# Padding rows, weight splits and weight loads in a fused attention and expert kernel: copies from DRAM in expert turns 6 to 9, one quarter split a slot by ScalarE and VectorE, staged loads on SyncE alone

## The chip, the cores and the metric

The kernel is one program on one core of a Trainium2 chip. The metric is the device time of one execution in microseconds (us). The core has five engines that run their own instruction lists and wait for one another on semaphores: TensorE (PE, its weight loads PEld), VectorE (DVE), ScalarE (ACT), GpSimd (POOL) and SyncE (SP). SP, ACT and POOL can start DMAs. In the profile, SPq, ACTq and so on are instructions of an engine's sequencer, such as register loads and DMA issues.

## What is computed

There are 8 sequences of 512 rows with 256 features, and two residual layers. The first is attention with 16 heads, whose values are modulated by a small gate and mixed with a field. The second is a mixture of 8 experts, of which each row uses the best two:

```python
x = x + attention(x, cond)                        # 16 heads, head size 16
gate_w = softmax(rmsnorm(x) @ wg + bias)          # 8 experts
cw = the two largest of gate_w, the others zero
h1 = relu(x @ W1[e] + b1[e])                      # 256 -> 512
h2 = relu(h1 @ W2[e] + b2[e])                     # 512 -> 512
x = x + sum over e of cw[e] * (h2 @ W3[e] + b3[e])  # 512 -> 256
```

Products are formed from float16 pairs: a number is split into a high half (its float16 value) and a low half (what is left), and a product is made of three matmuls.

## The kernel before

**The attention part** goes over the 8 sequences ("batches") in 16 slots each. Slot s of batch b is number 16 b + s, and FINAL is slot 0 of the last batch; "slot 4" below is FINAL + 4. In a slot, PE makes four score tiles with queries as rows (`b_tile`, L756), whose exponentials ACT takes (`exps`, L1074), and four score tiles of a slot six later (`a_tile`, L745), whose row maxima DVE takes (`reduce_head`, L1188). `pv` (L769) multiplies the exponentials of the slot before with the values. `PLAN` names further products by slot: among them `vs` in slot 7 (L886), the sum of a batch's values, whose input `vpart` POOL makes in `sum_values` at its slot 6, and `mt` (L890), the transposed maxima, which waits for `split_maxima` (L1192) on DVE. There are no more `a_tile`s from slot 10 of the last batch on.

**Routing.** After each batch, DVE and POOL choose the experts of its rows, and POOL scatters each row twice into `xs`, a DRAM table with a region for each expert (`scatter`, L611). A row of `xs` has 272 words: 256 of x, 8 of expert weight, and the row's number (`DEST`). Tiles of 256 rows of one expert are then worked off in 39 turns. Which tile comes when is in two tables: an early one, made in the last batch from batches 0 to 5, and a late one, made in turns 10 to 12. Rows behind the end of an expert's region must be padding (zeros, with the number of a dummy row of the output), so that a partly filled tile is harmless. SP writes them with `fill` (L433): eight DMAs of 768 rows each (816 KB) into `xs`, at each expert's end after batch 6, and one of 256 rows before slot 0 of the first batch. Their source is `pads`, a piece of the SBUF tensor `hl_both`, whose place the low halves of the hidden activations, `hl`, take later. POOL therefore waits for all of `filled` ahead of its first `take_hidden`.

**Weights.** An expert's weights (2 MB in float32) are loaded in two halves into `raw[:, 0]` and `raw[:, 1]` and split in quarters of 128x1024 into float16 high and low parts in the `arena`, by rank (the order in which experts are used). Ranks 0 to 3 are loaded by SP (`load_rank`, L422), whose waits hold a half back until the half of the rank before it has been split. Rank 0 is split by POOL in slots 3 to 6 (`split_first`, three operations for a quarter), ranks 1 and 2 by ACT (L1097) and DVE (L1445) in slots 8 to 15, one quarter a slot (`split_quarter`), ranks 3 to 7 in turns 0 to 4, two quarters within each `take_hidden`. The halves of ranks 4 to 7 are loaded by ACT (`load_half`, L1088).

**The expert turns.** PE's turn i (`body`) does `hidden(0, i + 1)`, the first product of the next tile (24 matmuls, L938); `turn(i + 2)`, which transposes the tile after it out of `x_tile` (4 operations, L912); `hidden(1, i)`, the second product (48 matmuls, L938); and `final(i - 1)`, the third one of the tile before (24 matmuls, L952). ACT evicts with ReLU (L1111), DVE makes high halves (L1411), POOL low halves (`hl`, L626). DVE's `take_final` weighs the result with the row's expert weight (L1420, L1427), POOL adds it to the output with two indirect DMAs (`scatter_result`, L633). DVE writes the next result only when those have landed (`y_out`).

There is one buffer `x_tile`. In SP's turn i the order is:

```python
sp.wait_ge(tile_turned, i + 2)     # PE has emptied x_tile
load_tile(i + 2)                   # L426, 256 KB
after(sp, y_done, i - 1)
load_tag(i, par)                   # L430: expert weights and row numbers
# turn 0 only: wait for the eviction of ("ot", 3), then load b3, 1 MB
# turn 5 only: keep_rows(B - 1), 512 KB
```

SP runs one turn ahead of PE: `load_tile(i + 2)` follows PE's `turn(i + 1)`, and PE needs its data for `turn(i + 2)`, one turn later. Turns 0 to 14 are written out, the others run in a loop. SP's turn 14 starts with a wait for the late table and for all scatters of rows.

Of the kernel before, what the change touches and what calls it, by code (L numbers as in the profile page):

```python
# [7 lines left out]
P = 128  # L8
# [65 lines left out]
    "dest": [P, T // P], "pad_dest": [P, PADS],  # L74
# [5 lines left out]
                "we2", "be2", "ln_g", "ln_b", "pad_dest", "dest", "upto")  # L80
# [68 lines left out]
FIRST_SPLIT_AT = {FINAL + 3 + c: c for c in range(4)}  # L149
SPLIT_AT = {FINAL + 8 + n: (1 + n // 4, n % 4) for n in range(4 * (AHEAD - 1))}  # L150
# [49 lines left out]
def model(nc, ctx, dram, sb, banks, xs, parts_dram, out):  # L200
# [17 lines left out]
    hl_both = sb("hl", [P, 2, 2, MT, TS], F16)  # L218
    hl = [hl_both[:, i, :, :, :] for i in range(2)]
# [28 lines left out]
    pads = carve(hl_both[:, :, :, :, :].rearrange("p w r m n -> p (w r m n)").bitcast(F32), 0, [P, PADS, ROW])  # L248
# [39 lines left out]
    dest = sb("dest_rows", [P, T // P], I32)  # L288
# [31 lines left out]
    cleared, ones_set, bank_cleared, fields_set = sem("cleared"), sem("ones_set"), sem("bank_cleared"), sem("fields_set")  # L320
# [27 lines left out]
    split_hi, split_lo, first_split, first_link = sem("split_hi"), sem("split_lo"), sem("first_split"), sem("first_link")  # L348
# [21 lines left out]
    def lows_before(rank, half):  # L370
        return 4 * (rank - 2) + 2 * half + 2
# [7 lines left out]
    def _(sp):  # L379
# [60 lines left out]
        for s in range(FIRST, LAST):  # L440
# [15 lines left out]
            if s == -1:  # L456
                sp.wait_ge(fields_set, 1)
                sp.dma_start(xs[NX * CAP:NX * CAP + TS, :].rearrange("(p r) n -> p r n", r=TS // P),
                             pads[:, 0:TS // P, :]).then_inc(filled, 16)
# [8 lines left out]
            if s == FINAL + 6:  # L468
                load_rank(1, 0)
            if s == FINAL + 8:  # L470
# [3 lines left out]
            if s == FINAL + 9:  # L474
                load_rank(1, 1)
            if s == FINAL + 11:
                load_rank(2, 0)
            if s == FINAL + 12:
                sp.wait_ge(ends_set, 1)
                for e in range(NX):  # L480
                    fill(sp.value_load(iend[0:1, e:e + 1], min_val=0, max_val=NX * CAP - S - TS))
            if s == FINAL + 13:
                load_rank(2, 1)
            if s == FINAL + 14:
                sp.wait_ge(tile_turned, 1)
                load_tile(1)
            if s == FINAL + 15:
                load_rank(3, 0)
        load_rank(3, 1)

        def body(i, par, nth):
# [26 lines left out]
    def _(pool):  # L518
# [64 lines left out]
        def weigh_rows(b):  # L583
# [7 lines left out]
            nc.gpsimd.tensor_copy(rows[:, :, DEST].bitcast(I32), dest[:, b * TT:(b + 1) * TT])  # L591
# [21 lines left out]

        def split_first(c):
            pool.wait_ge(raw_in[c // 2], 16)
            hi_part, lo_part = (arena[:, 0, n, c * QUARTER:(c + 1) * QUARTER] for n in range(2))
            nc.gpsimd.tensor_scalar(raw_quarter(c), raw_quarter(c), WSCALE, None, ALU.mult).then_inc(first_link, 1)
            pool.wait_ge(first_link, 2 * c + 1)
            nc.gpsimd.tensor_copy(hi_part, raw_quarter(c)).then_inc(first_link, 1)
            pool.wait_ge(first_link, 2 * c + 2)  # L620
# [993 lines left out]
```

## Time and profile before

| | |
|---|---|
| median of 3 runs | 1119.99 us (1118.44 to 1122.88) |
| profiled execution | 1116.14 us, of which the span from first to last instruction is 1114.2 us |
| mean granted TensorE clock | 0.917 |
| busy share of the span | PE 86%, DVE 67%, POOL 57%, PEld 52%, ACT 49% |
| chain of work that ended last | PE 68%, DVE 9%, POOL 7%, issue 5%, ACT 5%, DMA 3%, SP's queue 2% |

The engines' shares are means over stages with different limits. The attention part fills the span up to about 610 us, the expert turns the rest. The chain of waits is followed back from the last instruction, at each step to what released it.

### The profile page before, as it was taken

The page shows a single profiled execution, that of the slowest core. Times are in us where ns is not written, and L with a number is a line of the kernel's source. Part 1 is how long each engine was busy: PE and PEld are TensorE (multiplying, and loading weights), DVE is VectorE, ACT ScalarE, POOL GpSimd, SP SyncE. Part 2 cuts the span into 40 slices and gives each one's busy share as a digit, 9 for nine tenths or more (in the row PEclk, how much of TensorE's full clock was granted, in tenths as well). Part 3 has the DMA queues.
Part 4 walks back from the last instruction along what each step waited for, and adds up shares of the span by engine and source line. Part 5 has one row for each costly group of instructions (what it writes and reads, how often), then busy time and mean ns, then how long its engine had stood idle before and what let it go on. Part 6 is the DMA issues. An engine that isn't in the chain of part 4 may idle for free.

```text
span 1114.2 us, 24390 instructions
## 1 busy us (share of the span) xinstructions
PE 960.4 (86%) x7142; PEld 579.1 (52%) x7143; DVE 750.4 (67%) x1543; ACT 543.9 (49%) x1125; POOL 633.0 (57%) x752
## 2 busy tenths in 40 slices
PE   2689998898988989798847469999959999999993
PEld 1332332333333233232312258888848989899892
DVE  6468888696887878789853359767725655655562
ACT  2127776665866668575645345533313333333330
POOL 3323345455453455534394237887958787787874
PEclk9669999998998999899887589999979999999997
DMA  4716160532615135260236547433323233332322
GB/s 147 114 48 96 39 110 11 115 74 79 115 64 73 58 98 77 78 97 32 86 123 259 193 154 212 104 50 62 59 41 59 41 56 48 49 57 41 58 39 29
DMA packets 77567, 93.10 MB, mean 84 GB/s; under 512 B 18968, under 2 KB 69168, under 8 KB 75312
## 3 DMA queue, kind: packets, MB, share of 16 engines
q1 hardware_dynamic: 59792, 63.71, 24.8%
q0 software_dynamic: 14304, 19.15, 10.5%
q10 hardware_dynamic: 3392, 9.23, 2.5%
q8 instruction: 44, 0.72, 0.3%
q14 instruction: 35, 0.29, 0.1%
HBM read 53.25 MB, written 38.68 MB: 83 GB/s over the span
## 4 chain that ended last, share of the span: by engine, by line
PE 68%; DVE 9%; POOL 7%; issue 5%; ACT 5%; DMA 3%; SPq 2%; another core or an unknown queue 1%; ACTq 0%; DVEq 0%; POOLq 0%
PE bank L938 24%; PE bank L769 9%; PE bank L823 9%; PE bank L952 8%; PE bank L756 7%; PE bank L745 3%; ACT arena L1074 3%; DVE mx L1188 3%; POOL hl L626 2%; POOL out L633 2%; PE bank L829 2%; PE bank L897 2%; PE bank L912 2%; DMA raw<-in_we 1%
## 5 line engine op out<-in xcount | busy, mean ns | idle before, releaser
L1188 DVE TENSOR_REDUCE mx<-bank 128x1 f32<-128x512 f32 x512 | 327.5, 683 | 80.8 <-PE bank L745 54.4
L1074 ACT ACTIVATE arena<-bank 128x512 f32<-128x512 f32 x512 | 278.0, 597 | 96.1 <-PE bank L756 86.3
L626 POOL TENSOR_TENSOR hl<-hf,hh 128x256 f16<-128x256 f32 x316 | 239.2, 1125 | 113.5 <-DVE y_dest L1428 65.1
L1111 ACT ACTIVATE hf<-bank,w_b 128x256 f32<-128x256 f32 x316 | 132.1, 470 | 265.7 <-PE bank L938 255.6
L1411 DVE CAST hh<-hf 128x256 f16<-128x256 f32 x316 | 157.4, 519 | 114.6 <-ACT hf L1111 107.6
L756 PE MATMUL bank<-arena 49*128 49x512 f16 x512 | 174.6, 410 | 42.2 <-ACT arena L1074 25.7
L938 PE MATMUL bank<-hh,arena 128*128 128x256 f16 x1248 | 209.6, 275 | 0.0
L745 PE MATMUL bank<-arena 48*128 48x512 f16 x512 | 175.6, 409 | 17.6 <-DVE mx L1188 17.6
L938 PE MATMUL bank<-hl,arena 128*128 128x256 f16 x624 | 171.3, 275 | 0.0
L769 PE MATMUL bank<-arena 128*17 128x512 f32 x1024 | 146.4, 646 | 0.0
L756 PEld LDWEIGHTS bank<-arena 49*128 49x128 f16 x512 | 37.7, 95 | 200.2 <-ACT arena L1074 150.8
L633 POOL DMA_INDIRECT out<-y,y_dest x78 | 123.6, 1585 | 22.2 <-issue 17.5
L938 PEld LDWEIGHTS bank<-hh,arena 128*128 x1248 | 123.1, 99 | 15.1
L938 PE MATMUL bank<-x_parts,arena 128*128 128x256 f16 x960 | 112.7, 275 | 4.7 <-DVE arena L1445 3.0
L952 PE MATMUL bank<-arena,hh 128*128 x624 | 104.4, 273 | 1.6 <-DVE y L1420 1.2
L938 PEld LDWEIGHTS bank<-x_parts,arena 128*128 x960 | 94.4, 99 | 18.4 <-issue 6.8
L823 PE MATMUL bank<-arena,raw 128*128 128x512 f16 x288 | 82.2, 431 | 19.5 <-DVE raw L1398 19.5
L952 PE MATMUL bank<-arena,hl 128*128 x312 | 85.0, 273 | 0.0
L611 POOL DMA_INDIRECT xs<-rows,slot x64 | 62.9, 982 | 19.9 <-issue 17.1
L952 PEld LDWEIGHTS bank<-arena,hh 128*128 128x128 f16 x624 | 61.0, 98 | 9.3 <-issue 2.2
L938 PEld LDWEIGHTS bank<-hl,arena 128*128 x624 | 61.6, 99 | 7.6
L527 POOL CAST arena<-arena 128x512 f16<-128x512 f32 x32 | 20.0, 624 | 77.7 <-ACT arena L1031 77.7
(223 smaller groups left out, 1090.7 us busy)
## 6 DMA issues: line engine op xcount, KB each, us to landing
arena<-parts_dram SPq DMA_DIRECT2D x96, 128.0 KB, 7.0
x_tile<-xs SPq DMA_DIRECT2D x41, 256.0 KB
parts_dram<-arena SPq DMA_DIRECT2D x16, 512.0 KB
raw<-in_we SPq DMA_DIRECT2D x8, 1024.0 KB
raw<-in_we ACTq DMA_DIRECT2D x8, 1024.0 KB
xs<-hl SPq DMA_DIRECT2D x8, 816.0 KB
arena<-in_xT SPq DMA_DIRECT2D x8, 512.0 KB, 4.6
arena<-in_x SPq DMA_DIRECT2D x8, 512.0 KB, 6.1
```

The costliest lines, as they stand in the source:

```text
L626: nc.gpsimd.tensor_tensor(hl[which][:, par, m, :], hf[which][:, par, m, :], hh[which][:, par, m, :], ALU.subtract).then_inc(lo[which], 1)
L633: pool.indirect_dma_start(out=out, out_offset=bass.IndirectOffsetOnAxis(ap=y_dest[:, s:s + 1], axis=0), in_=y[:, s, :], in_offset=None, co ...
L745: nc.tensor.matmul(a_bank[no % A_RING][:, :], q[r, par, h // 2, at * P:(at + 1) * P], k[r, par, h // 2, :], start=True, stop=True).then_in ...
L756: nc.tensor.matmul(b_bank[no % B_RING][:, :], k[r, par, h // 2, at * P:(at + 1) * P], q[r, par, h // 2, :], start=True, stop=True).then_in ...
L769: last = nc.tensor.matmul(pv_bank[HW * h:HW * h + SUM + 1, :], v[:, par, jt, g * G + h, :], pr[:, jt, h, :], start=(jt == 0), stop=(jt == ...
L823: done = nc.tensor.matmul(out_ap, a, c, start=(first and n == 0), stop=(last and n == 2), skip_group_check=True)
L938: last = nc.tensor.matmul(out, weights(name, part, e, k, c), a, start=(k == 0 and n == 0), stop=(k == K - 1 and n == 2), skip_group_check= ...
L952: last = nc.tensor.matmul(y_bank[:, s * E:(s + 1) * E], a, weights("w3", part, e, k, slice(0, E)), start=(k == 0 and n == 0), stop=(k == M ...
L1074: nc.scalar.activation(pr[:, s % TT, n, :], b_bank[no % B_RING][:, :], ACT.Exp, scale=SCALE).then_inc(b_read, 1)
L1111: nc.scalar.activation(hf[which][:, par, m, :], layer[which][m // 2][:, m % 2 * TS:(m % 2 + 1) * TS], ACT.Relu, bias=bias[which][:, bass.d ...
L1188: V.tensor_reduce(mx[:, g % 2, s % TT, c:c + 1], a_bank[no % A_RING][:, :], X, ALU.max).then_inc(a_read, 1)
L1411: nc.vector.tensor_copy(hh[which][:, par, m, :], hf[which][:, par, m, :]).then_inc(hi[which], 1)
```

## The change

1. `pads` becomes an input in DRAM, and `fill` copies from DRAM to DRAM. The SBUF piece, its memset and the conversion of its row numbers go; `hl` becomes two plain tensors; row numbers are kept as float32 and converted when they are used. The eight fills move from SP's slot 12 into SP's turns 6 to 9, two in each, behind `load_tag`. POOL's wait for `filled` moves from ahead of its first `take_hidden` to turn 10, ahead of the first `scatter` of the last batch.
2. `split_first` goes. Rank 0 is split like the others by ACT and DVE, so that slots 4 to 15 each hold one quarter of ranks 0, 1 and 2. SP's loads of ranks 1 to 3 move to slots 6, 8, 10, 12 and 14, and the last to behind the slots, as before.
3. ACT's `load_half` goes. SP loads ranks 4 to 7 in its turns 0 to 3: the first half behind `load_tile`, the second at the turn's end, each behind a wait for the splits that empty its half of `raw`.

In the diff below, the three functions `body` are SP's, POOL's (its two lines on turn 10) and ACT's, in this order.

```diff
-FIRST_SPLIT_AT = {FINAL + 3 + c: c for c in range(4)}
-SPLIT_AT = {FINAL + 8 + n: (1 + n // 4, n % 4) for n in range(4 * (AHEAD - 1))}
+RANK_AT = {FINAL + 6 + 2 * n: (1 + n // 2, n % 2) for n in range(2 * AHEAD - 1)}
+SPLIT_AT = {FINAL + 4 + n: (n // 4, n % 4) for n in range(4 * AHEAD)}
...
     def lows_before(rank, half):
-        return 4 * (rank - 2) + 2 * half + 2
+        return 4 * (rank - 1) + 2 * half + 2
...
         def load_rank(rank, half):
-            if rank == 1:
-                sp.wait_ge(first_split, 2 * half + 2)
-            elif rank > 1:
+            if rank > 0:
                 sp.wait_ge(split_lo, lows_before(rank, half))
...
-            sp.dma_start(xs[bass.ds(end, S + TS), :].rearrange("(p r) n -> p r n", r=PADS), pads[:, :, :])\
+            sp.dma_start(xs[bass.ds(end, S + TS), :].rearrange("(p r) n -> p r n", r=PADS), dram["pads"])\
...
-            if s == FINAL + 12:
-                sp.wait_ge(ends_set, 1)
-                for e in range(NX):
-                    fill(sp.value_load(iend[0:1, e:e + 1], min_val=0, max_val=NX * CAP - S - TS))
...
         def body(i, par, nth):
...
             load_tile(i + 2)
+            r = split_rank(i)
+            if r is not None and r + 1 < NX:
+                load_rank(r + 1, 0)
             if not (isinstance(i, int) and i < 1):
                 after(sp, y_done, i - 1)
                 load_tag(i, par)
...
                 sp.dma_start(b3[:, :, :], dram["b3"]).then_inc(b3_in, 16)
+            if r is not None and r + 1 < NX:
+                load_rank(r + 1, 1)
             if isinstance(i, int) and i == 5:
                 keep_rows(B - 1)
+            if isinstance(i, int) and 6 <= i < 10:
+                sp.wait_ge(ends_set, 1)
+                for e in range(2 * (i - 6), 2 * (i - 5)):
+                    fill(sp.value_load(iend[0:1, e:e + 1], min_val=0, max_val=NX * CAP - S - TS))
...
-            if s in FIRST_SPLIT_AT:
-                split_first(FIRST_SPLIT_AT[s])
-
-        pool.wait_ge(filled, 16 * (NX + 1))
+
         take_hidden(0, 0, 0)
...
             elif now == 10:
                 targets(B - 1)
+                pool.wait_ge(filled, 16 * (NX + 1))
                 scatter(0, 2)
...
         def body(i, par, nth):
-            if r is not None and r > AHEAD:
-                load_half(r, 1)
             take_hidden(0, i + 1, 1 - par, r)
...
             take_hidden(1, i, par, r)
-            if r is not None and r + 1 < NX:
-                load_half(r + 1, 0)
```

## Rows read from the trace of the kernel before

**Rows 1.** Busy time by stretch: PE, PEld, DVE, ACT, POOL, granted clock, DMA.

```profile
547.80:563.30 15.50, 12.22 (x82) 4.39 (x80) 14.12 (x25) 10.73 (x25) 11.75 (x6) 1.00 0.32 129
563.30:573.30 10.00, 1.82 (x6) 0.64 (x6) 0.42 (x1) 0.00 (x0) 9.60 (x7) 0.59 0.78 238
573.30:583.70 10.40, 7.51 (x44) 1.52 (x42) 8.06 (x14) 7.80 (x14) 9.01 (x10) 0.90 0.29 101
603.90:622.00 18.10, 4.11 (x34) 2.49 (x34) 0.00 (x0) 0.01 (x1) 5.97 (x7) 0.75 1.01 378
...
657.00:664.50 7.50, 7.50 (x54) 6.13 (x54) 1.92 (x4) 2.38 (x4) 1.48 (x3) 0.76 0.14 37
```

**Rows 2.** Timeline of slots 2 to 10 of the last batch (start, duration, work).

```profile
542.13 0.17 DVE L1192 TENSOR_SCALAR mxp<-mx 128x16 f16<-128x16 f32 x1
...
555.21 2.08 DVE L1192 TENSOR_SCALAR mxp<-mx 128x16 f16<-128x16 f32 x1
...
571.48 1.22 PE L886 MATMUL bank<-hh,x_parts 128*128 128x256 f32 x2 [10.01 <-POOL hh L557]
...
578.15 1.22 DVE L1445 SCALAR_TENSOR_TENSOR arena<-raw,arena 128x1024 f16<-128x1024 f32 x1 [1.01 <-ACT arena L1097]
...
583.74 1.23 DVE L1192 TENSOR_SCALAR mxp<-mx 128x16 f16<-128x16 f32 x1
```

**Rows 3.** Timeline from slot 15 of the last batch into turn 0.

```profile
607.33 0.39 PE L756 MATMUL bank<-arena 49*128 49x512 f16 x2
...
621.99 1.06 ACT L1097 ACTIVATE arena<-raw 128x1024 f16<-128x1024 f32 x1 [18.13 <-DMA raw<-in_we]
622.95 1.06 ACT L1074 ACTIVATE arena<-bank 128x512 f32<-128x512 f32 x2
...
623.59 1.09 PE L756 MATMUL bank<-arena 49*128 49x512 f16 x2 [14.88 <-ACT arena L1074]
...
628.15 1.58 DVE L1445 SCALAR_TENSOR_TENSOR arena<-raw,arena 128x1024 f16<-128x1024 f32 x1
...
637.33 1.12 PE L912 MATMUL bank<-w_ident,x_tile 128*128 128x128 f32 x4 [2.66 <-DMA x_tile<-xs]
```

**Rows 4.** Timeline of SP's queue: DMA issues, from slot 12 to turn 6.

```profile
596.78 13.52 SPq L433 DMA_DIRECT2D xs<-hl  x8
...
631.59 0.39 SPq L426 DMA_DIRECT2D x_tile<-xs  x1
...
720.11 0.38 SPq L430 DMA_DIRECT2D tile_tag<-xs  x1
```

**Rows 5.** Chain of waits through turns 1 to 7 (start, duration, work).

```profile
656.79 1.11 PE bank L912 x4
657.90 6.62 PE bank L938 x48
664.53 2.62 PE bank L952 x24
...
670.20 0.44 PE bank L912 x4
670.64 5.24 PE bank L938 x48
675.88 2.62 PE bank L952 x24
...
682.90 0.44 PE bank L912 x4
...
690.72 2.62 PE bank L952 x24
...
695.96 0.44 PE bank L912 x4
...
728.71 0.44 PE bank L912 x4
```

**Rows 6.** Timeline of DVE in turns 1 and 7.

```profile
666.48 1.23 DVE L1445 SCALAR_TENSOR_TENSOR arena<-raw,arena 128x1024 f16<-128x1024 f32 x1 [0.63 <-ACT arena L1097]
...
728.22 0.76 DVE L1420 SCALAR_TENSOR_TENSOR y<-bank,w_b 128x256 f32<-128x256 f32 x2 [3.45 <-DMA out<-y,y_dest]
```

More of the change, by code:

```diff
@@ L73 @@
     "tri": [P, P], "count": [P, TILES_MAX + 2], "upto": [P, NX, NX],
-    "dest": [P, T // P], "pad_dest": [P, PADS],
+    "dest": [P, T // P], "pads": [P, PADS, ROW],
 }
@@ L217, in model @@
     hh = [sb(f"hh{i}", [P, 2, MT, TS], F16) for i in range(2)]
-    hl_both = sb("hl", [P, 2, 2, MT, TS], F16)
-    hl = [hl_both[:, i, :, :, :] for i in range(2)]
+    hl = [sb(f"hl{i}", [P, 2, MT, TS], F16) for i in range(2)]
     y = sb("y", [P, SUB, E])
@@ L456, in _ @@
             if s == -1:
-                sp.wait_ge(fields_set, 1)
                 sp.dma_start(xs[NX * CAP:NX * CAP + TS, :].rearrange("(p r) n -> p r n", r=TS // P),
-                             pads[:, 0:TS // P, :]).then_inc(filled, 16)
+                             dram["pads"][:, 0:TS // P, :]).then_inc(filled, 16)
             if s == FINAL - SLOTS + 8:
@@ L467, in _ @@
                 load_rank(0, 1)
-            if s == FINAL + 6:
-                load_rank(1, 0)
-            if s == FINAL + 8:
+            if s in RANK_AT:
+                load_rank(*RANK_AT[s])
+            if s == FINAL + 9:
                 sp.wait_ge(scattered, 16 * 2 * TT * (SNAPSHOT + 1))
@@ L473, in _ @@
                 load_tag(0, 0)
[L474 to L477, printed above, removed]
-            if s == FINAL + 12:
-                sp.wait_ge(ends_set, 1)
-                for e in range(NX):
-                    fill(sp.value_load(iend[0:1, e:e + 1], min_val=0, max_val=NX * CAP - S - TS))
             if s == FINAL + 13:
-                load_rank(2, 1)
-            if s == FINAL + 14:
                 sp.wait_ge(tile_turned, 1)
                 load_tile(1)
-            if s == FINAL + 15:
-                load_rank(3, 0)
-        load_rank(3, 1)
+        load_rank(AHEAD, 1)
         def body(i, par, nth):
@@ L590, in weigh_rows @@
                                     ALU.mult).then_inc(picked_set, 1)
-            nc.gpsimd.tensor_copy(rows[:, :, DEST].bitcast(I32), dest[:, b * TT:(b + 1) * TT])
+            nc.gpsimd.tensor_copy(rows[:, :, DEST], w["dest"][:, b * TT:(b + 1) * TT])
             pool.wait_ge(row_link, n + 1)
@@ L612, in scatter @@
                                         in_=rows[:, t, :], in_offset=None).then_inc(scattered, 16)
[L614 to L620, printed above, removed]
-            nc.gpsimd.tensor_tensor(lo_part, raw_quarter(c), hi_part, ALU.subtract).then_inc(first_split, 1)
         def take_hidden(which, i, par):
@@ L644, in _ @@
         nc.gpsimd.memset(low["wv"][:, :, E + NX:VW], 0.0).then_inc(cleared, 1)
-        nc.gpsimd.memset(pads[:, :, :], 0.0).then_inc(cleared, 1)
         pool.wait_ge(second_in, 16 * len(SECOND_LOADS))
@@ L764, in pv @@
             if s % SLOTS == 0:
-                pe.wait_ge(cleared, 12)
+                pe.wait_ge(cleared, 11)
                 pe.wait_ge(bank_cleared, 1)
@@ L1082, in weigh @@
             nc.scalar.activation(gate[:, :, :], logit[:, :, :], ACT.Exp).then_inc(gate_exp, 1)
-        def load_half(rank, half):
-            e = act.value_load(order[0:1, rank:rank + 1], min_val=0, max_val=NX - 1)
-            act.wait_ge(split_lo, lows_before(rank, half))
-            here = dram["we"][:, bass.ds(e, 1), half * HALF:(half + 1) * HALF].rearrange("p a n -> p (a n)")
-            act.dma_start(raw[:, half, :], here).then_inc(raw_in[half], 16)
         def split_quarter(rank, c):
             act.wait_ge(raw_in[c // 2], 16 * (rank + 1))
-            if (rank, c) == (1, 0):
+            if (rank, c) == (0, 0):
                 act.wait_ge(parts_out, 32 * B)
+                act.wait_ge(x_lo, B)
             elif (rank, c) == (7, 0):
@@ L1427, in take_final @@
                 nc.vector.tensor_scalar(y[:, s, :], y[:, s, :], tag[:, par, s, bass.ds(e, 1)], None, ALU.mult)
-            nc.vector.tensor_copy(y_dest[:, :], tag[:, par, :, DEST - E].bitcast(I32)).then_inc(y_done, 1)
+            nc.vector.tensor_copy(y_dest[:, :], tag[:, par, :, DEST - E]).then_inc(y_done, 1)
         def split_quarter(rank, c):
-            if (rank, c) == (1, 0):
+            if (rank, c) == (0, 0):
+                dve.wait_ge(parts_done, 4 * B)
+            elif (rank, c) == (1, 0):
                 side, no = USES["c1", 1, B - 1]
@@ L1442, in split_quarter @@
                 dve.wait_ge(misc_ready[evicted_at[0]], evicted_at[1] + 1)
-            dve.wait_ge(split_hi, 4 * (rank - 1) + c + 1)
+            dve.wait_ge(split_hi, 4 * rank + c + 1)
             hi_part, lo_part = (arena[:, rank, n, c * QUARTER:(c + 1) * QUARTER] for n in range(2))
@@ L1462, in _ @@
                                ALU.mult, ALU.subtract).then_inc(wg_set, 1)
-        chain(V.tensor_copy(dest[:, :], w["dest"][:, :]))
-        dve.wait_ge(cleared, 12)
+        dve.wait_ge(cleared, 11)
         chain(V.tensor_copy(start[:, :], region[:, :]))
@@ L1577, in layout @@
     dest = np.arange(T, dtype=np.float32).reshape(-1, P).T
-    pad_dest = (T + np.arange(P * PADS) % TS).astype(np.float32).reshape(P, PADS)
+    pads = np.zeros((P * PADS, ROW), np.float32)
+    pads[:, DEST] = T + np.arange(P * PADS) % TS
     wqkv, bqkv = np.asarray(i["L0_cond_Wqkv"]), np.asarray(i["L0_cond_bqkv"])
```

22 lines of the change are left out of this document (9 added, 13 removed).

## The prediction

> **What bounds the kernel now.** I read the table of stretches first, because the engines' shares are means over an attention part and an expert part. Around the last batch it shows two holes of PE: 8 us in the ten from 563.3, while POOL is busy for 9.60, and some 14 of the 18 from 603.9, while the DMA engines are full and move 378 GB/s [rows 1]. The timeline names what ended them. At 571.48 `vs` had waited 10.01 us for POOL, whose `sum_values` stands behind its splits of rank 0 [rows 2]. At 623.59 PE had waited 14.88 us for ACT, and ACT 18.13 us for a half of rank 2 [rows 3]; SP had put eight fills into the same queue ahead of it, the issuing alone took 13.52 us [rows 4]. From 657 us on the chain of waits is PE alone, turn after turn [rows 5]; there, any wait of PE is paid in full. So the change takes work out of two holes and puts other work into a stretch without any.
>
> **Last batch, slots 4 to 9.** Without POOL's splits `vs` is ready when PE comes to it, and the next limit is DVE. From 547.8 to the `mxp` that opens slot 10, at 583.74, DVE is busy for 14.12 + 0.42 + 8.06 = 22.6 us of 35.9 [rows 1, 2]. The change adds four quarters of 1.22 us, which makes 27.5. One `mxp` took 2.08 us beside POOL's split, where another took 0.17 [rows 2]; that gives back 1.9. A quarter can also wait for ACT's half of it, 1.01 us in the row shown [rows 2]. With that wait in none of the six slots DVE needs 25.6 us (10.3 gained), with it in all and nothing given back 33.6 (2.3 gained). DVE has other evictions to do meanwhile in about half of the slots, so I take 28.6: **7.3 us gained**. ACT's four quarters of 1.06 us [rows 3] lie beside this; it is busy for 10.73 of the first 15.5 us [rows 1], less than DVE.
>
> **Slots 14 and 15.** With no fills ahead of it, the half of rank 2 is there when ACT wants it, 18.13 us before 621.99, and its quarter is done by 605. The next bound is then PE's score tiles of slot 15, which ended at 607.33 + 0.39 = 607.7; ACT took their exponentials at 622.95 [rows 3]. **15.2 us gained.** POOL's wait for `filled` goes as well, but it was over by then and gives nothing. What follows is late next in the same way as before: SP's last load behind the slots waits for the last quarter of rank 2, and `load_tile(2)` stands behind it.
>
> **The loads of ranks 4 to 7 on SP.** That same place gives the price of the moved loads. The quarter ended at 628.15 + 1.58 = 629.73; SP then issued 1 MB of weights and, at 631.59, `load_tile(2)`; PE could transpose at 637.33 [rows 3, 4]. That is 7.6 us from the split to the tile; 1.31 MB at 378 GB/s are 3.5 of it, 4.1 are waits, register loads, issues and latency. The change repeats this order in SP's turns 0 to 3: `load_rank(r + 1, 1)` waits for the last quarter of rank r, which ACT and DVE split behind `hidden(1, i)`, and `load_tile(i + 3)` is queued behind it on SP and in the queue. Before, SP issued that tile as soon as PE had emptied the buffer.
>
> In turn 1, `hidden(1, 1)` ended at 664.53, and its last quarter at 666.48 + 1.23 = 667.71, 3.2 us later [rows 5, 6]. With 7.6 more the tile comes 10.8 us after the product. PE wants it at 670.20, 5.7 us after it [rows 5]: a wait of 5.1. The same for the two next ones: 675.88 to 682.90 is 7.0 us (3.8 to wait), 690.72 to 695.96 is 5.2 (5.6 to wait) [rows 5]. **14.5 us lost** in three turns. DVE is busier in some turns, and each microsecond by which its quarter comes later adds one for each turn: up to 3 more.
>
> These waits also cost clock. After the wait that ended at 656.79 the transposes took 1.11 us instead of 0.44 and the 48 matmuls 6.62 instead of 5.24 [rows 5], in a stretch with a mean granted clock of 0.76 [rows 1], so in part at the lower of the two levels, 1.2 GHz. That is 2.05 us for a wait of 9 us; for the shorter ones it is between 0 and 2.05. After 2.66 us of waiting the transposes also took 1.12 [rows 3], so I take the full price: **6.2 us lost**.
>
> For turn 3, PE waits for its tile behind b3 already. Now the second half of rank 4 is in the same queue between them; before, ACT's queue moved the same bytes at the same time. Between nothing and 1.05 MB at 378 GB/s, 2.8 us; near the lower end, **0.5 lost**.
>
> **The fills in turns 6 to 9.** Two of them stand behind a tag and ahead of the next `load_tile`. No row shows a copy from DRAM to DRAM. If it runs at the rate of the fills from SBUF, 378 GB/s, 1.93 MB with the tile take 5.1 us, with the 4.1 above 9.2 from the tag to the tile (SP issues a fill in 13.52 / 8 = 1.7 us [rows 4], less than its 0.84 MB take to move). The tag issued at 720.11 is followed by the transposes at 728.71, 8.6 us later [rows 4, 5]; of the four such pairs the others leave 8.1, 10.1 and 10.8. That is a wait of 0.6, then 0.5, too short to be sure of a lower clock. The result's indirect DMAs run beside the fills, and DVE waits up to 3.45 us for them already [rows 6], so I take **2 lost** in all. At half the rate it is 14 (below).
>
> The Trainium skill has a figure for such copies in "DMA: Bandwidth & Descriptors", section "Latency and other measured facts": between DRAM tensors 214 GB/s in each direction at the full rate. By it a tile would come 13.1 us behind its tag, and the sum would be about 10 us higher, 1131; no run here shows such a copy yet.
>
> **Costed at nothing:** the memset and the conversions of row numbers that go or move (single operations in the start-up or beside a longer chain), eight DMA issues of ACT (ACT waits for PE in the turns), and POOL's later wait for `filled`, since the last fills are issued a turn and more ahead of it.
>
> **Sum.** -7.3 - 15.2 + 14.5 + 6.2 + 0.5 + 2 = +0.7 us, on the profiled execution's own 1116.14: 1116.8. The median of the runs is 3.9 above that execution, so the forecast is **1121 us**. Differences under 0.5% (5.6 us) can't be told from no change here.
>
> **Rivals.** (1) *The copies are slow*, which ends slower. Reading and writing both go to DRAM, so the rate may be half: 1.93 MB at 189 GB/s are 10.2 us, a tile comes 14.3 us behind its tag. PE then waits 5.7 us at the first pair and 4.2 at the third (the shift by the first covers the second, and so on), with the clock 14 us: 1133. It decides from a delay of 10.75 us on, a rate under 290 GB/s; 1126 to 1135. For it: the path is new. Against it: the DMA engines moved 378 GB/s one way [rows 1].
>
> (2) *The loads on SP hide*, which ends faster: the tile is not held up behind the weights, the 14.5 + 6.2 fall away, and the time is 1100. For it: the bytes are the same, and the tile is wanted a turn after the buffer is free. Against it: the order of waits in SP's list, and the 7.6 us measured for the same order. The Trainium skill's "DMA: Bandwidth & Descriptors", section "Issuing engines are not separate DMA queues", speaks for it: all DMAs run on the same 16 engines, and issuing from several engines saves only issue time. By that rule the move costs SP's issues alone, and the time is that of this rival. What the rule leaves out is the wait that SP does ahead of each load.
>
> (3) *The clock stays up* through waits of 4 to 6 us: 6.2 less, 1115. (4) *DVE gains little* in slots 4 to 9, the lower bound of 2.3: 1126.
>
> **Chances and range.** The forecast 0.42, (1) 0.30, (2) 0.12, (3) 0.08, (4) 0.08. The range from 1107 to 1133 leaves out (2) and the far end of (1). The likeliest case's own range is 1115 to 1126. Faster by over 0.5%: (2), half of (3) and a tail of the forecast, 0.20. Slower: (1) and (4), 0.37. Within: 0.43.
>
> **What the changed profile would show.** `vs` without a wait and no idle time of PE over 5 us from slot 4 to slot 15; ACT without the 18 us wait; the last batch over some 22 us earlier. In turns 2, 3 and 4, PE's transposes waiting 4 to 6 us for `x_tile`, SP's wait in `load_rank` released by DVE's L1445 of old, and a clock under 1 behind it. In turns 7 to 10, no wait at the transposes over 1 us; waits of 4 us and more there mean rival (1). If these transposes still follow one another at 12.7 and 13.1 us (670.20, 682.90, 695.96 [rows 5]), my reading of SP's order is wrong.

## The result, and the profile after

| | before | after |
|---|---|---|
| median of 20 runs each | 1118.99 us (1115.0 to 1123.69) | 1123.14 us (1117.99 to 1131.36) |
| ratio | | 1.0040, 95% interval 1.0024 to 1.0057 |
| profiled execution | 1116.14 us | 1124.42 us, of which the span is 1122.4 |
| mean granted clock | 0.917 | 0.917 |

The median is 0.4% longer, within the 0.5% that the prediction called no change; the interval does not contain 1, so the small loss is real. The forecast was 1121 us. Underneath, the trace moved by 25 us one way and by 31 the other.

Busy time by stretch after the change, columns as in [rows 1], for three of the stretches shown there:

```profile
547.80:563.30 15.50, 13.65 (x88) 5.27 (x88) 13.95 (x27) 12.26 (x25) 0.41 (x1) 1.00 0.37 136
563.30:573.30 10.00, 8.01 (x45) 1.77 (x45) 9.48 (x15) 8.98 (x18) 4.55 (x5) 1.00 0.77 252
603.90:622.00 18.10, 13.74 (x100) 10.11 (x99) 10.09 (x16) 10.44 (x21) 10.26 (x13) 0.81 0.38 125
```

The two holes of PE are filled: 8.01 us busy instead of 1.82, and 13.74 instead of 4.11. Timelines of the last batch after the change, rows that answer to [rows 2, 3]:

```profile
544.46 0.16 DVE L1160 TENSOR_SCALAR mxp<-mx 128x16 f16<-128x16 f32 x1
...
565.78 0.70 PE L863 MATMUL bank<-hh,x_parts 128*128 128x256 f32 x2
...
577.16 1.23 DVE L1160 TENSOR_SCALAR mxp<-mx 128x16 f16<-128x16 f32 x1
...
603.46 1.09 ACT L1051 ACTIVATE arena<-bank 128x512 f32<-128x512 f32 x2 [0.16 <-issue]
...
615.01 0.66 PE L889 MATMUL bank<-w_ident,x_tile 128*128 128x128 f32 x4
```

`vs` (565.78) has no wait, where it had 10.01 us, and the last exponentials of slot 15 come at 603.46. Before, the row was:

```profile
624.23 1.08 ACT L1074 ACTIVATE arena<-bank 128x512 f32<-128x512 f32 x2 [0.21 <-PE bank L756]
```

Then the expert turns. From here on, "the transposes of turn n" are those of the call `turn(n)`, which stands in PE's turn n - 2 and reads the tile that SP loads in its own turn n - 2; the prediction and the expectations often count by PE's own turns instead. PE's transposes out of `x_tile` in turns 3 to 10, which answer to [rows 5]:

```profile
634.64 1.12 PE L889 MATMUL bank<-w_ident,x_tile 128*128 128x128 f32 x4 [10.63 <-DMA x_tile<-xs]
652.41 1.11 PE L889 MATMUL bank<-w_ident,x_tile 128*128 128x128 f32 x4 [4.27 <-DMA x_tile<-xs]
669.98 1.11 PE L889 MATMUL bank<-w_ident,x_tile 128*128 128x128 f32 x4 [3.07 <-DMA x_tile<-xs]
689.22 1.11 PE L889 MATMUL bank<-w_ident,x_tile 128*128 128x128 f32 x4 [4.98 <-DMA x_tile<-xs]
702.14 0.60 PE L889 MATMUL bank<-w_ident,x_tile 128*128 128x128 f32 x4
713.05 0.60 PE L889 MATMUL bank<-w_ident,x_tile 128*128 128x128 f32 x4
725.92 0.66 PE L889 MATMUL bank<-w_ident,x_tile 128*128 128x128 f32 x4 [1.79 <-DMA x_tile<-xs]
740.36 0.66 PE L889 MATMUL bank<-w_ident,x_tile 128*128 128x128 f32 x4 [1.23 <-DMA x_tile<-xs]
```

Waits of 4.27, 3.07 and 4.98 us in turns 4 to 6 (SP's turns 2 to 4) stand where the forecast had 5.1, 3.8 and 5.6. From 713 us on the turns take 12.9 and 14.4 us (the next three 13.2, 13.2 and 13.0), though a transpose waits for its tile for 1.79 us at most; before, they took 10.9 (one 11.6). The chain of waits says what bounds them. It no longer runs through PE alone, as in [rows 5], but around the result:

```profile
714.03 1.70 POOL out L615
715.74 0.31 issue
716.04 9.42 DMA out<-y,y_dest
...
725.66 0.77 DVE y L1388 x2
...
728.81 1.55 POOL out L615
...
730.67 9.24 DMA out<-y,y_dest
...
742.67 1.54 POOL out L615
...
744.52 8.61 DMA out<-y,y_dest
```

This is a ring. POOL adds the result to the output with two indirect DMAs of 128 rows each, of which the rows above follow the second; DVE may write the next `y` only when both have landed; POOL can send it only then. From a landing to the next issue it takes 730.67 - 725.46 = 5.2 us, and one turn later 744.52 - 739.91 = 4.6, so the ring needs some 5 us and the landing. Before, this issue, from the timeline of POOL,

```profile
724.25 1.58 POOL L633 DMA_INDIRECT out<-y,y_dest  x1 [0.30 <-issue]
```

had landed by 728.22, when DVE went on [rows 6]: 4.0 us at most. For the results before and behind it this was 4.5 and 4.7 us. That is a ring of 9 to 10 us, hidden under a turn of 10.9. Now the landing takes 8.6 to 9.4 us and the ring up to 14.6. What fills the DMA engines meanwhile is in SP's queue:

```profile
713.80 0.38 SPq L425 DMA_DIRECT2D tile_tag<-xs  x1
715.33 1.67 SPq L428 DMA_DIRECT2D xs<-in_pads  x2
717.84 0.41 SPq L421 DMA_DIRECT2D x_tile<-xs  x1
```

and in the stretch in which these two copies move:

```profile
716.00:725.50 9.50, 8.13 (x75) 7.06 (x72) 3.33 (x4) 3.58 (x9) 6.42 (x9) 1.00 0.80 233
```

It moved 233 GB/s with the DMA engines busy for 0.80, the tile and the result included, where the stretch with the fills from SBUF had moved 378 [rows 1].

PE does not wait for the result itself in these turns. It meets the ring through SP's list: SP issues a tag only when DVE is done with the result before (`y_done`), and the copies and the next tile's load stand behind the tag. The chain of waits goes this way at the fourth of these late transposes, from the tag to PE; the single row below is the same product without a wait, earlier in the same chain:

```profile
755.76 0.38 SPq L425
...
759.75 7.02 DMA x_tile<-xs
766.82 0.66 PE bank L889 x4
767.47 0.21 issue
767.69 7.09 PE bank L915 x48
```

```profile
702.74 5.24 PE bank L915 x48
```

The four waits at the transposes (1.79, 1.23, 0.80 and 1.56 us) add up to 5.4 us. Behind two of them PE also ran slower: the granted clock was 0.88 from 725.92 to 740.36 and 0.87 from 766.82 to 779.86, in part at the lower of its two levels, against 1.00 in the same turns before. From turn 8 to turn 13 this makes 66.8 us for 55.2: PE is idle for 6.5 us more and busy for 5.1 more. The first wait, 1.79 us, owes nothing to the ring, since DVE had not waited for a landing ahead of that tag; there the tile itself stands behind two copies in SP's list.

The lengths of the stages, each from one row to the next of the named kind (us). Each trace is one execution; their attention parts differ by several us for no reason that the edits give, so the start is set to the `mxp` of slot 2. The second stage differs so too, with the clock: it takes 26.3 us after the change at a granted clock of 0.68, and some 23 us at 0.86 in `padding_in_sbuf`, which has the same attention part.

| stage | before | after | splits alone | copies alone | ACT loads |
|---|---|---|---|---|---|
| `mxp` of slot 2 (start) | 542.13 | 544.46 | 542.07 | 548.79 | 541.88 |
| to the `mxp` that opens slot 10 | 41.6 | 32.7 | 32.4 | 41.6 | 32.5 |
| to the last `exps` of slot 15 | 40.5 | 26.3 | 26.0 | 28.2 | 26.2 |
| to the transposes of turn 2 | 13.1 | 11.6 | 19.4 | 12.7 | 12.8 |
| to those of turn 3 | 19.5 | 19.6 | 17.6 | 18.2 | 18.1 |
| to those of turn 7 | 49.9 | 67.5 | 50.5 | 50.3 | 50.0 |
| to those of turn 16 | 114.4 | 126.7 | 115.6 | 129.2 | 127.8 |
| to the end of the span | 293.1 | 293.5 | 292.9 | 294.3 | 293.3 |

The last three columns belong to experiments below. After against before: -8.9, -14.2, -1.5, +0.2, +17.6, +12.3, +0.5, and 2.3 of a later start, +8.2 for the two spans. The medians are 4.2 us apart; without the start the stages give 5.9.

### The profile page after: what moved, and what is told of

It is laid out like the page before. It is cut to its first block, busy times and chain, and to the rows that moved or that the text cites. A ratio compares the mean times of both kernels' runs of the same rounds, so it can differ in the third digit from the quotient of the medians.

```text
span 1122.4 us, 24379 instructions
## 1 busy us (share of the span) xinstructions
PE 972.4 (87%) x7142; PEld 582.8 (52%) x7143; DVE 746.4 (67%) x1546; ACT 549.1 (49%) x1129; POOL 609.6 (54%) x738
## 4 chain that ended last, share of the span: by engine, by line
PE 67%; DVE 10%; DMA 7%; issue 6%; ACT 5%; POOL 2%; SPq 1%; another core or an unknown queue 1%; ACTq 0%; DVEq 0%; POOLq 0%
PE bank L915 23%; PE bank L746 9%; PE bank L800 9%; PE bank L733 7%; PE bank L929 7%; ACT arena L1051 3%; PE bank L722 3%; DVE mx L1156 3%; DMA x_tile<-xs 3%; DMA out<-y,y_dest 2%; PE bank L806 2%; PE bank L874 2%; PE bank L889 2%; POOL out L615 1%; DVE arena L1420 1%
## 5 line engine op out<-in xcount | busy, mean ns | idle before, releaser
L608 POOL TENSOR_TENSOR hl<-hf,hh 128x256 f16<-128x256 f32 x316 | 237.8, 1121 | 128.5 <-DVE y_dest L1396 79.8
L1379 DVE CAST hh<-hf 128x256 f16<-128x256 f32 x316 | 150.5, 497 | 132.4 <-ACT hf L1083 120.3
L915 PE MATMUL bank<-hh,arena 128*128 128x256 f16 x1248 | 215.7, 280 | 0.9 <-issue 0.9
L733 PE MATMUL bank<-arena 49*128 49x512 f16 x512 | 172.2, 404 | 28.6 <-issue 13.8
L915 PE MATMUL bank<-hl,arena 128*128 128x256 f16 x624 | 174.2, 279 | 0.0
L915 PE MATMUL bank<-x_parts,arena 128*128 128x256 f16 x960 | 115.8, 279 | 5.1 <-DVE x_parts L1371 4.0
L915 PEld LDWEIGHTS bank<-x_parts,arena 128*128 x960 | 96.0, 100 | 19.5 <-issue 6.6
L800 PE MATMUL bank<-arena,raw 128*128 128x512 f16 x288 | 84.0, 439 | 19.5 <-DVE raw L1366 19.5
L889 PE MATMUL bank<-w_ident,x_tile 128*128 128x128 f32 x164 | 28.0, 298 | 44.4 <-DMA x_tile<-xs 44.3
```

Of the source, the lines that this page charges most:

```text
L608: nc.gpsimd.tensor_tensor(hl[which][:, par, m, :], hf[which][:, par, m, :], hh[which][:, par, m, :], ALU.subtract).then_inc(lo[which], 1)
L733: nc.tensor.matmul(b_bank[no % B_RING][:, :], k[r, par, h // 2, at * P:(at + 1) * P], q[r, par, h // 2, :], start=True, stop=True).then_in ...
L800: done = nc.tensor.matmul(out_ap, a, c, start=(first and n == 0), stop=(last and n == 2), skip_group_check=True)
L915: last = nc.tensor.matmul(out, weights(name, part, e, k, c), a, start=(k == 0 and n == 0), stop=(k == K - 1 and n == 2), skip_group_check= ...
L1379: nc.vector.tensor_copy(hh[which][:, par, m, :], hf[which][:, par, m, :]).then_inc(hi[which], 1)
```

## Experiments

### The weight loads: who issues them, and in which order

ACT issues the halves of ranks 4 to 7 again, all else as changed (`act_loads`):

```diff
 # SP's body
-            if r is not None and r + 1 < NX:
-                load_rank(r + 1, 0)
...
-            if r is not None and r + 1 < NX:
-                load_rank(r + 1, 1)
 # ACT's body
+            if r is not None and r > AHEAD:
+                load_half(r, 1)
             take_hidden(0, i + 1, 1 - par, r)
...
             take_hidden(1, i, par, r)
+            if r is not None and r + 1 < NX:
+                load_half(r + 1, 0)
```

> Part 3 of the change undone: ACT loads the halves of ranks 4 to 7 again, SP's turns 0 to 3 hold no load_rank; all else as changed. Theory (SP's wait for the last quarter holds load_tile back, and PE pays for it): the waits of PE at the transposes of turns 2, 3 and 4 (4 to 6 us each, with a slower clock behind them) vanish, and the time falls by 16 to 19 us from the changed kernel's 1123, to about 1106. Rival (the waits come from the splits of rank 0 or from the DMA engines being full): the waits stay, the time stays within 4 us of 1123.

SP keeps the loads, but the second half of a rank goes behind the next turn's `load_tile` (`tile_first`):

```diff
             load_tile(i + 2)
             r = split_rank(i)
+            if r is not None and r > AHEAD:
+                load_rank(r, 1)
             if r is not None and r + 1 < NX:
                 load_rank(r + 1, 0)
...
-            if r is not None and r + 1 < NX:
-                load_rank(r + 1, 1)
```

> SP still does all loads, but the second half of a rank is loaded one SP turn later, behind that turn's load_tile instead of ahead of it; same bytes, same queue, same number of waits. Theory (the order in SP's list is the cause): the waits at the transposes of turns 2 to 4 vanish as with ACT's loads, about 1106. Rival (one queue for weights and tiles is the cause): the tiles still come late behind 1 MB of weights, the waits shrink by less than half, 1115 to 1123.

`act_loads` took 1105.96 us, ratio to before 0.9891 (0.9857 to 0.9924); `tile_first` 1108.42 us, 0.9905 (0.9883 to 0.9928). The transposes of turns 3 to 6 in `act_loads`:

```profile
631.59 1.12 PE L884 MATMUL bank<-w_ident,x_tile 128*128 128x128 f32 x4 [9.07 <-DMA x_tile<-xs]
645.04 0.60 PE L884 MATMUL bank<-w_ident,x_tile 128*128 128x128 f32 x4
657.74 0.60 PE L884 MATMUL bank<-w_ident,x_tile 128*128 128x128 f32 x4
670.64 0.60 PE L884 MATMUL bank<-w_ident,x_tile 128*128 128x128 f32 x4
```

and in `tile_first`:

```profile
648.96 0.60 PE L889 MATMUL bank<-w_ident,x_tile 128*128 128x128 f32 x4
661.66 0.60 PE L889 MATMUL bank<-w_ident,x_tile 128*128 128x128 f32 x4
674.36 0.60 PE L889 MATMUL bank<-w_ident,x_tile 128*128 128x128 f32 x4
```

In both the three waits are gone, and with them the slow transposes (1.11 us becomes 0.60 in these rows). In `tile_first` SP still moves the same bytes, the second half of a rank one turn later. So the price of the moved loads, 1123.14 - 1105.96 = 17 us, is that of the order of SP's list: SP stands in `load_rank(r + 1, 1)` until the last quarter of a rank is split, and the tile's load stands behind it. How much of a wait is SP's own and how much is the half moving ahead of the tile, these runs do not separate. In the changed kernel the three tiles came 6.8, 6.8 and 7.0 us behind the end of that split, where the prediction took 7.6.

Both runs also show what the padding copies do when nothing else is late. The first tile behind a pair of them:

```profile
707.90 1.11 PE L884 MATMUL bank<-w_ident,x_tile 128*128 128x128 f32 x4 [4.35 <-DMA x_tile<-xs]
```

This is from `act_loads`. The same wait is 4.71 us in `tile_first` and 3.78 in `copies_alone` (below), where the changed kernel had 1.79.

### The padding copies: how large a piece, and how many a turn

A fill of 816 KB is moved in 16 pieces of 52 KB; here they are cut to 6528 bytes, 128 pieces (`small_descr`):

```diff
-            sp.dma_start(xs[bass.ds(end, S + TS), :].rearrange("(p r) n -> p r n", r=PADS), dram["pads"])\
+            sp.dma_start(xs[bass.ds(end, S + TS), :].rearrange("(p r) n -> p r n", r=PADS), dram["pads"],
+                         max_dma_last_dim=PADS * ROW * 4)\
```

> The padding copies are cut into pieces of 6528 bytes, as the fills from SBUF were, instead of 16 pieces of 52 KB; all else as changed. Theory (a result's indirect DMA waits behind whole 52 KB pieces on each DMA engine): the landing of the result's DMA in turns 6 to 9 falls from 9 us to 3 to 5, the four turns take 11 to 12 us instead of 13 to 14.4, and the time falls by 6 to 11 us to 1112 to 1117. Rival (the copies fill the engines or DRAM for as long as they last, whatever the pieces): landing stays at 8 to 9 us, the time within 3 us of 1123.

1122.98 us, ratio 1.0027 (1.0000 to 1.0055), the time of the changed kernel. The result's DMA lands as late as in the changed kernel:

```profile
719.65 8.84 DMA out<-y,y_dest
733.70 8.21 DMA out<-y,y_dest
746.51 9.17 DMA out<-y,y_dest
```

The theory of the large pieces fell. Next, one copy in each of SP's turns 2 to 9 instead of two in each of 6 to 9 (`one_a_turn`):

```diff
-            if isinstance(i, int) and 6 <= i < 10:
+            if isinstance(i, int) and 2 <= i < 10:
                 sp.wait_ge(ends_set, 1)
-                for e in range(2 * (i - 6), 2 * (i - 5)):
-                    fill(sp.value_load(iend[0:1, e:e + 1], min_val=0, max_val=NX * CAP - S - TS))
+                fill(sp.value_load(iend[0:1, i - 2:i - 1], min_val=0, max_val=NX * CAP - S - TS))
```

> One padding copy in each of SP's turns 2 to 9 instead of two in each of turns 6 to 9; all else as changed. Theory (a result's DMA waits for as much copying as stands in front of it, and a few us of that fit into the slack of a turn): the landing falls to 5 to 6 us, the turns of 13 to 14 us fall to about 11, and the time falls by 7 to 12 us to 1111 to 1116. Rival (each copy costs its share wherever it stands): eight turns lose 1.5 us each instead of four 3, the time stays within 3 us of 1123.

1124.05 us, ratio 1.0039 (1.0006 to 1.0072): a miss of the total, which is the rival's. The turns from 7 on do what the theory said: three turns take 10.9 us each and the next 13.0 (12.7 in `splits_alone` below, which has no copies there), and the stage from turn 7 to 16 takes 118.1 us instead of 126.7. The result lands in 6.4 to 7.1 us, not in 5 to 6, and the ring takes 11.2 to 12.0 us: a ring that is a little longer than the turn is not paid at once. But two of the copies stand ahead of tiles that are late already, and these (turns 5 and 6, the last two rows) come later still:

```profile
653.48 0.86 PE L888 MATMUL bank<-w_ident,x_tile 128*128 128x128 f32 x4 [3.72 <-DMA x_tile<-xs]
674.79 1.11 PE L888 MATMUL bank<-w_ident,x_tile 128*128 128x128 f32 x4 [6.64 <-DMA x_tile<-xs]
697.27 1.11 PE L888 MATMUL bank<-w_ident,x_tile 128*128 128x128 f32 x4 [8.16 <-DMA x_tile<-xs]
```

With ACT's loads given back, this price should be gone (`act_loads_one_a_turn`, the edits of `act_loads` and `one_a_turn` together):

> The changed kernel with ACT issuing the raw halves of ranks 4 to 7 as before the change, and one padding copy in each of the SP queue's turns 2 to 9 instead of two in each of turns 6 to 9. Theory (two copies in one turn hold the result's indirect DMA, one alone lets it land within the turn, and without the raw loads in SP's list no tile is late): the four turns of 12.9 to 14.4 us go back to about 10.9, about 8.5 us under the run in which ACT alone was given back its loads (1106), so about 1097. Rival (the eight copies and the raw loads share the DMA engines in the early turns, so the bytes cost the same wherever they stand): no change from 1106, or some us above it, with tiles late in turns 3 to 6.

1097.73 us, ratio 0.9824 (0.9777 to 0.9871): the total as expected, but the trace does not show the expected way. Its tile of turn 8 is late by 5.06 us, behind a copy and the 512 KB of `keep_rows`, that turn takes 16.1 us, and the four next 12.7, 10.9, 12.1 and 11.3; from turn 3 to turn 16 it takes 175.5 us, only 2.3 less than `act_loads`, and the other 3.0 us between these two traces lie ahead of turn 3, where the edit changes nothing. Where the 8 us between the medians come from is not shown. The copies then were held back until the result of an earlier turn has landed, to keep them out of the ring (`copies_after_result`):

```diff
                 sp.wait_ge(ends_set, 1)
+                sp.wait_ge(y_out, 16 * SUB * (i - 1))
                 fill(sp.value_load(iend[0:1, i - 2:i - 1], min_val=0, max_val=NX * CAP - S - TS))
```

> The same as the run with ACT's loads and one copy a turn, but each copy waits in SP's list until the result of an earlier turn has landed, so that it falls between two of the result's indirect DMAs. Theory (the copies cost time only through the result's DMA, which DVE waits for): landing of the result back near 2.4 us from the 6 to 7 us seen with one copy a turn, and 1094 to 1098. Rival (the wait holds back the tile loads behind it in SP's list): waits of the transposes for the tile in turns 3 to 9, and 1100 or more.

1102.40 us, ratio 0.9874 (0.9837 to 0.9912); the rival was right, and the trace takes 178.1 us from turn 3 to turn 16. The results on the chain of waits land in 3.7 to 4.2 us, but tiles now wait behind the held copies, 2.71, 2.63 and 2.09 us at the transposes of turns 5, 7 and 8. Last, the same one copy a turn, but in SP's turns 1 to 4 and 6 to 9 (`copies_off_turn_5`):

```diff
+FILL_AT = (1, 2, 3, 4, 6, 7, 8, 9)
...
-            if isinstance(i, int) and 2 <= i < 10:
+            if isinstance(i, int) and i in FILL_AT:
```

> The changed kernel with ACT loading ranks 4 to 7 and one padding copy in each of SP's turns 1 to 4 and 6 to 9, so none stands behind the store of the batch's rows in turn 5. In the run with one copy in each of turns 2 to 9 that store and a copy stood ahead of a tile in turn 5, and the tile was late by 5.06 us. Theory (that wait is the last one the copies make): 4 to 5 us under that run, some 1093, the fastest of all. Rival (the copy in turn 1 stands ahead of the tile of turn 3, which waits for its own load by 9 us already): that tile comes some 4 us later, and the time stays at 1097.

1098.33 us, ratio 0.9815 (0.9775 to 0.9854). The theory's total, 1093, was missed; the rival's came, but not for the rival's reason, since the tile of turn 3 waits for 9.34 us where it waited for 9.06. The wait of 5.06 us is gone, and the trace takes 171.3 us from turn 3 to turn 16 where it took 175.5 (177.8 in `act_loads`, with pairs of copies, and 166.1 in `splits_alone`, without any there), but its `mxp` of slot 2 came 4 us later, and the medians don't tell the two placements apart.

### The padding copies: is it that both sides are DRAM?

The padding is read once into SBUF, into the half of `raw` that no split needs any more, and copied from there in the same turns (`padding_in_sbuf`):

```diff
+    pads = carve(raw_words, HALF, [P, PADS, ROW])
...
-            sp.dma_start(xs[bass.ds(end, S + TS), :].rearrange("(p r) n -> p r n", r=PADS), dram["pads"])\
+            sp.dma_start(xs[bass.ds(end, S + TS), :].rearrange("(p r) n -> p r n", r=PADS), pads[:, :, :])\
...
                 keep_rows(B - 1)
+                sp.wait_ge(split_lo, 4 * NX)
+                sp.dma_start(pads[:, :, :], dram["pads"]).then_inc(pads_in, 16)
...
                 sp.wait_ge(ends_set, 1)
+                sp.wait_ge(pads_in, 16)
```

> The changed kernel, with the padding rows read once into SBUF (into the second half of the raw area, after the last split has read it) and the eight copies in turns 6 to 9 made from there: the same bytes at the same places, but half of the traffic no longer DRAM to DRAM. Theory (the copies last long because both of their sides are DRAM): the median landing of a pair falls from 6.3 us to 4 to 5, the result's DMA from 9 to about 6, the four turns lose some 6 us instead of 12.3, and the time is about 1117. Rival (the copies hold the result's DMA by the bytes they write): landings unchanged, 1123.

1116.87 us, ratio 1.0008 (0.9979 to 1.0038). That is 6 us under the changed kernel by the medians and 0.3% by the ratios, whose intervals overlap; its ten executions lie between 1110.79 and 1124.36 us, so the times alone leave the size open. The median landing of a copy fell from 6.3 to 4.6 us, and the ring's DMA, by the chain of waits:

```profile
697.72 7.06 DMA out<-y,y_dest
...
709.83 7.72 DMA out<-y,y_dest
...
722.76 6.67 DMA out<-y,y_dest
...
734.04 7.00 DMA out<-y,y_dest
```

From turn 7 to turn 16 it took 120.56 us, 6.1 more than before the change; the changed kernel took 12.3 more. In this trace the theory holds in size: half of the loss goes with the source. The other half stays with copies from SBUF in the same place, and these do not reach the rate of the eight fills: over the first two landings shown the DMA engines moved 241 and 264 GB/s, the tile and the result included, not 378.

### The parts one by one

The kernel before with the second part alone, the splits: rank 0 split by ACT and DVE, SP's new load slots; the copies from SBUF stay at slot 12, ACT loads ranks 4 to 7 (`splits_alone`; its edit is the change's own lines on `FIRST_SPLIT_AT`, `SPLIT_AT`, `RANK_AT`, `lows_before` and `split_first`, and on the slots in which SP loads the first two tiles).

> The kernel before with the second part of the change alone: rank 0 split by ACT and DVE one quarter a slot from slot 4, ranks 1 to 3 after it, and the raw halves of ranks 0 to 3 loaded at SP's new slots; the padding copies stay at slot 12 from SBUF, and ACT loads ranks 4 to 7. Theory (the change gained 8.8 us by slot 10 through this part, and the rest of its 23 us ahead of turn 2 through the copies' going from slots 12 to 15): 7 to 9 us faster, about 1111. Rival (the weights' loads of ranks 1 to 3, now a few slots apart from the copies' place, give the second gain too): 15 us faster or more. Other rival (the last batch's end is set by the copies, so what slots 4 to 9 gain is waited away by slot 15): 0 to 2 us faster.

1096.10 us, ratio 0.9792 (0.9766 to 0.9817). The theory fell, and its first rival was right: the splits give both gains. Then the first part alone (`copies_alone`; the change's own lines on `pads`, `fill` and `filled`):

> The kernel before with the first part of the change alone: the padding copied from DRAM, two experts in each of SP's turns 6 to 9, nothing at slot 12; the first rank still split on POOL, the splits of ranks 1 to 3 from slot 8, ACT loading ranks 4 to 7. Theory (the wait of the exps of slot 15 is for a raw half that stands behind the eight copies in SP's list; either part takes it away, so their gains don't add): the exps come some 12 to 15 us earlier, turns 7 to 16 cost some 12 us more, and the time is 0 to 4 us under that of before, 1114 to 1119; with the run of the splits alone (22 us) the two would then give 22 to 26, where both together gave 13. Rival (the copies' place alone gives what the splits gave, less the price of the turns): 8 us or more under before. Other rival (without the earlier splits the raw halves are late at slot 15 anyway, since ranks 2 and 3 wait for their splits): slower than before by 8 us or more.

1118.54 us, ratio 0.9984 (0.9960 to 1.0008): within 0.5%, as the first theory said. The stage table shows why the two don't add. Up to the last exponentials either part alone takes away 12.3 to 14.5 us of the 40.5, and both together 14.2. What the copies' move did was to bring the weights' loads out from behind eight fills; the splits do that as well, since with them two raw halves are issued ahead of the fills. SP's queue with the splits alone:

```profile
579.20 6.45 SPq L420 DMA_DIRECT2D raw<-in_we  x2
587.36 12.26 SPq L431 DMA_DIRECT2D xs<-hl  x8
601.80 0.00 SPq L424 DMA_DIRECT2D x_tile<-xs  x1
```

where before one half had to wait until 611.75, behind the fills of 596.78 [rows 4]:

```profile
611.75 0.01 SPq L422 DMA_DIRECT2D raw<-in_we  x1
```

The price of leaving the fills at slot 12 is now in the next stage. The second tile's load stands behind them:

```profile
610.78 1.11 PE L891 MATMUL bank<-w_ident,x_tile 128*128 128x128 f32 x4 [11.71 <-DMA x_tile<-xs]
```

That stage takes 19.4 us instead of the changed kernel's 11.6. So the copies' move is worth 7 to 8 us here (12.8 in `act_loads`) and costs 11 to 15 later. By the medians: the splits alone gain 22 us, the copies' move on top of them loses 10 (`act_loads` has just these two), and SP's loads lose 17 more.

## Why the prediction came out right, and which of its steps did not

The forecast of 1121 us lies 2 us from the median, and the change made a difference of 0.4%. The two holes, the waits behind SP's loads and their sizes were right. That the sum came so near is luck all the same: one term was off by 10 us, and smaller errors of the other sign took half of it back.

1. *Slots 4 to 9*, 7.3 us gained (2.3 to 10.3): measured 8.9 in the stage to slot 10, 9.2 with the splits alone, none with the copies alone. POOL's hole is gone as read.
2. *Slots 14 and 15*, 15.2 us gained: measured 14.2; the last batch ends 22.3 us earlier in the trace (turn 2's transposes at 615.01 instead of 637.33), as forecast, and 24.6 earlier if counted from slot 2. The size and the wait were right, but the reason given, "no fills ahead of it", was one of two: moved loads do the same with the fills in place. By this step the first part of the change was a gain; on top of the splits it was a loss.
3. *The loads of ranks 4 to 7 on SP*, 14.5 us of waits and 6.2 of clock: measured 12.3 (4.27 + 3.07 + 4.98) and, out of the 17.6 by which that stage grew, 5.3 for the rest. The waits are where they were forecast, and the two runs show that it is the order of SP's list. As to the clock, the 48 matmuls behind the last of these waits took 6.72 us in the chain of waits (before, 6.62 at a mean clock of 0.76, and 5.24 without a wait [rows 1, 5]). Rival (3), a clock that stays up, falls. The rule of the Trainium skill under "DMA: Bandwidth & Descriptors", section "Issuing engines are not separate DMA queues", that other issuers save issue time alone, spoke for rival (2), 1100 us. `tile_first` agrees with the rule: with all loads on SP it took 1108.42 us, within what the executions differ by of the 1105.96 with ACT's loads. Rival (2) fell all the same, because in the changed kernel the move also put a load's wait ahead of the next tile in one engine's list.
4. *Turn 3*, 0.5 us lost: measured 0.2 between the transposes of turns 2 and 3.
5. *The fills*, 2 us lost: measured 12.3. **This is the step that failed**, a mis-sized term, in two ways. The rate was taken from the stretch with eight fills out of SBUF, 378 GB/s; the stretch with two copies moved 233, under the 290 from which rival (1) was to decide. The source is not all of it, since copies from SBUF in the same place moved 241 and 264. From tag to transposes it took 12.1, 12.3, 11.0 and 11.1 us (the first is 713.80 to 725.92), over the forecast's 9.2 and over the 10.75 from which rival (1) was to decide, but under its 14.3. And the tag was taken to come when it came before. The prediction had named the result's DMAs ("DVE waits up to 3.45 us for them already") and not costed them: with a landing of 8.6 to 9.4 us for one of 4.0 to 4.7 at most, DVE is done later, the next tag and the copies behind it go out later, and the next tile is late again, by 0.8 to 1.6 us in three turns in a row behind the first one's 1.79. PE paid 5.4 us of waits at its transposes and most of the rest in a lower clock behind two of them; the prediction had taken its waits as "too short to be sure of a lower clock". The slack could be read in the trace of before: a ring of 9 to 10 us in a turn of 10.9. The signal that it named for rival (1), waits of 4 us at the transposes, did not show in this kernel, and would have missed a loss of rival (1)'s size. How much of the 12.3 is due to the tile's own way behind the copies and how much to the ring, no run separates; the first tile behind a pair waited for 3.8 to 4.7 us in the three runs in which no tile was late before it.

The Trainium skill's figure for such copies, 214 GB/s between DRAM tensors ("DMA: Bandwidth & Descriptors", section "Latency and other measured facts"), is near the 233 measured, which hold the tile's and the result's bytes too. By it, the prediction put the sum some 10 us higher, which would have made this term about 12; as a price it was the better one.

The errors: the turns 6 to 9 lost 10.3 us more than forecast and the end of the span 0.5; turns 4 to 6 lost 3.1 less, turn 3 lost 0.3 less, the slots gained 0.6 more (8.9 + 14.2 for 22.5), and 1.5 were gained up to turn 2 that no term had. That leaves some 5 us by the traces; the medians lie 3.5 above the forecast's change, and a difference of this size is within what single executions differ by.

Still open: why copies from SBUF cost the ring 3 us a landing too, and through which part of the DMA path the copies hold the indirect one. The size of the pieces is ruled out by a run.

## What to carry to other kernels

Look in the list of each engine that issues DMAs for what stands behind a new wait or a long transfer: a load that waits for another engine's progress, put ahead of a tile's load, cost 17 us here, and the same load behind the next tile's load cost nothing that the runs can tell. A loop that runs through a DMA's landing (result, semaphore, next result) has a slack, the length of a turn less the landing and the way back; find it in the profile before you put bulk traffic beside it. Time the parts of a change alone: of three parts one was worth 22 us and the other two took it back, and the whole read as no change; the kernel with that part alone is the fastest seen here, 1096 us, with those that spread the copies one a turn beside ACT's loads next to it, 1098.

## What the runs showed of the hardware that was not expected

Beside a pair of copies from DRAM to DRAM (816 KB each), the second of two indirect accumulates of 128 rows landed in 8.6 to 9.4 us in the changed kernel, instead of 4.0 to 4.7 at most before (5.4 once in `splits_alone`, without copies); beside the same pair from SBUF in 6.7 to 8.1, beside a single copy a turn in 6.4 to 7.1 (`one_a_turn`). Cutting the copies' pieces from 52 KB to 6.5 KB changed neither that nor the time. The stretch with two such copies, a tile and a result moved 233 GB/s with the DMA engines busy for 0.80, and 241 and 264 GB/s with copies from SBUF, where a stretch with fills from SBUF behind one another had moved 378.
